# Layer 0 of a three-layer interaction network: six full K tiles and one rounded tile in the place of seven K tiles, with another order of the opening

### What does this kernel compute?

```python
# x: (1024, 39, 16); b batch, m and h fields, D columns, o units
prev = x
for k in range(3):                      # 39*39, 128*39, 128*39 rows of weights
    z = jnp.einsum('bmd,bhd->bdmh', x, prev).reshape(b, D, m * h)
    t = jnp.transpose(jnp.einsum('bdc,co->bdo', z, ws[k]) + bs[k], (0, 2, 1))
    t = t / jnp.sqrt(jnp.sum(t * t, axis=(-2, -1), keepdims=True))
    logit.append(t)
    prev = t
return jnp.sum(jnp.concatenate(logit, axis=1), axis=-1)
```

### What does the change do?

- Layer 0 has six K tiles of 128 rows: the 11 rows beside the 117 hold pairs of shifts 18 and 19 for 33 of the fields. The 12 pairs left (6 fields, 2 shifts) are laid in three copies at partitions 0, 32 and 64 of one tile of 76 rows and are done as low x high, high x high and high x low of rounded parts, in one rounded matmul. For that xa is loaded with three variants, and each tile has one more product, a rounding on ScalarE and a subtraction on GpSimd.
- The turns at which GpSimd makes the products and TensorE does the layer 0 matmuls move.
- In the opening, half of x is loaded on a semaphore of its own, the layer 1 weights are asked for only when all of tile 0's x is there, and the layer 2 weights reuse the same buffer, after tile 1's x. VectorE makes all six products of tile 0. Rounding the layer 1 weights goes between the steps of tile 0, and TensorE does matmuls on a tile of ones ahead of and between the first ones. ScalarE does a square root first of all.

```diff
-K0 = -(-SHIFTS // PER_K)
-LAST_K0 = (SHIFTS - PER_K * (K0 - 1)) * FIELDS
-K0_PARTS = [PER_K * FIELDS] * (K0 - 1) + [LAST_K0]
+
+
+
+K0 = SHIFTS // PER_K
+THREE = PER_K * FIELDS
+EXTRA = 128 - THREE
+LAST = PER_K * K0
+KS = K0 // 2
+REST = FIELDS - EXTRA * KS
+COPIES, RESTS = (0, 32, 64), 64 + 2 * REST
...
-Z0_FIRST = 4
+Z0_FIRST = K0
+X0_HALF = 3
+WARM_UPS = (46, 10, 8, 14)
 
 
 TURN1_AT, TURN2_AT = {15: 0, 25: 1}, 7
-LAYER0_AT = [6, 7, 9, 12, 17, 18, 21]
+LAYER0_AT, REST_AT = [6, 7, 9, 12, 17, 18], 12
+LAYER0_FIRST_AT, REST_FIRST_AT = [15, 16, 17, 18, 19, 20], 18
 FEATURES_AT, ROOT_AT = 31, 32
 SQUARE2_AT, LAYER1_AT, SQUARE0_AT, SQUARE1_AT, HIGH0_AT = 10, {15: 0, 26: 1}, 23, 27, 35
-ROUND2_AT = [2, 4, 6, 8, 10]
-Z0_AT = {0: (0, 1, 2), 5: (3,), 10: (4, 5), 15: (6,)}
+ROUND_FIRST_AT, ROUND2_AT = {1: 3, 3: 4}, [8, 10, 12, 14, 17]
+Z0_AT, Z0_FIRST_AT = {0: (0, 1, 2), 5: (3,), 10: (4, 5)}, {10: (0, 1, 2), 12: (3,), 14: (4,), 16: (5,)}
+REST_Z_AT, ROUND_Z_AT, LOW_Z_AT = 0, 4, 7
+REST_Z_FIRST_AT, ROUND_Z_FIRST_AT, LOW_Z_FIRST_AT = 9, 13, 15
...
-LOW2_AT = [14, 22, 28, 38, 66]
+LOW2_AT = [36, 44, 52, 60, 72]
+LOW_FIRST_AT, COLUMNS_FIRST_AT = {2: 2, 10: 3, 18: 4}, 6
...
-        xa = sb("xa", [128, ROWS])
+        xa = sb("xa", [128, KS, ROWS])
+        xsa = sb("xsa", [RESTS, ROWS])
+        xsb = sb("xsb", [RESTS, ROWS])
...
+        zr = sb("zr", [RESTS, ROWS], f32r)
...
-        ws = sb("ws", [128, 2, FIELDS, UNITS])
+        wsa = sb("wsa", [RESTS, UNITS])
+        wsb = sb("wsb", [RESTS, UNITS])
+        wr = sb("wr", [RESTS, UNITS], f32r)
+        ws = sb("ws", [128, FIELDS, UNITS])
...
+            def load_xa(i, done):
                 for r in range(PER_K):
-                    n = len(range(r, SHIFTS, PER_K))
-                    sp.dma_start(x0[r * FIELDS:(r + 1) * FIELDS, 0:n, :],
-                                 bass.AP(x2.tensor, r * NROWS + col,
-                                         [[NROWS, FIELDS], [PER_K * NROWS, n], [1, ROWS]])).then_inc(x0_loaded, 16)
+                    sp.dma_start(xa[r * FIELDS:(r + 1) * FIELDS, :, :],
+                                 bass.AP(x2.tensor, i * ROWS, [[NROWS, FIELDS], [0, KS], [1, ROWS]])).then_inc(done, 16)
+                sp.dma_start(xa[THREE:128, :, :],
+                             bass.AP(x2.tensor, i * ROWS, [[NROWS, EXTRA], [EXTRA * NROWS, KS], [1, ROWS]])
+                             ).then_inc(done, 16)
+
+            def load_x0(i, first, last, done):
+                n = last - first
+                for r in range(PER_K):
+                    sp.dma_start(x0[r * FIELDS:(r + 1) * FIELDS, first:last, :],
+                                 bass.AP(x2.tensor, (r + first * PER_K) * NROWS + i * ROWS,
+                                         [[NROWS, FIELDS], [PER_K * NROWS, n], [1, ROWS]])).then_inc(done, 16)
+
+            def load_extra(i, e, done):
+
+                sp.dma_start(x0[THREE:128, e::2, :],
+                             bass.AP(x2.tensor, (LAST + e) * NROWS + i * ROWS,
+                                     [[NROWS, EXTRA], [EXTRA * NROWS, KS], [1, ROWS]])).then_inc(done, 16)
+
+            def load_rest(i, done):
+                first = EXTRA * KS
+                for p in COPIES:
+                    sp.dma_start(xsa[p:p + 2 * REST, :],
+                                 bass.AP(x2.tensor, first * NROWS + i * ROWS, [[0, 2], [NROWS, REST], [1, ROWS]])
+                                 ).then_inc(done, 16)
+                    sp.dma_start(xsb[p:p + 2 * REST, :],
+                                 bass.AP(x2.tensor, (first + LAST) * NROWS + i * ROWS,
+                                         [[NROWS, 2], [NROWS, REST], [1, ROWS]])).then_inc(done, 16)
+
+            def load_x(i):
+                load_rest(i, x0_loaded)
+                load_xa(i, x0_loaded)
+                load_x0(i, 0, K0, x0_loaded)
+                load_extra(i, 0, x0_loaded)
+                load_extra(i, 1, x0_loaded)
...
+            load_xa(0, x0_first)
+            load_x0(0, 0, X0_HALF, x0_first)
+            load_extra(0, 0, x0_first)
+            load_extra(0, 1, x0_first)
+            load_x0(0, X0_HALF, K0, x0_loaded)
+            sp.wait_ge(rests_zeroed, 4)
+            load_rest(0, x0_loaded)
+            for p in COPIES:
+                sp.dma_start(wsa[p:p + 2 * REST, :], rest_of(w0a)).then_inc(ws_rest_loaded, 16)
+                sp.dma_start(wsb[p:p + 2 * REST, :], rest_of(w0b)).then_inc(ws_rest_loaded, 16)
...
+                    if k == 1:
+                        sp.wait_ge(wl_ready, n + 1)
+                    sp.dma_start(ws[:, a:b, :], w[:, a:b, :]).then_inc(ws_loaded[k][n], 16)
+
+            sp.wait_ge(x0_loaded, X0_REST)
             load_weights(0, w1)
             load_xrow(0)
-            sp.dma_start(identity[:], eye).then_inc(identity_loaded, 16)
+            sp.wait_ge(acc0_ready, 1)
+            load_x(1)
+            load_xrow(1)
...
-                p = K0_PARTS[j]
-                nc.gpsimd.tensor_tensor(x0[0:p, j, :], x0[0:p, j, :], xa[0:p, :], ALU.mult).then_inc(done, 1)
+                nc.gpsimd.tensor_tensor(x0[:, j, :], x0[:, j, :], xa[:, j // 2, :], ALU.mult).then_inc(done, 1)
+
+            def rest_product(i):
+                pool.wait_ge(x0_loaded, X0_REST + i * X0_DMAS)
+                nc.gpsimd.tensor_tensor(xsa[:], xsa[:], xsb[:], ALU.mult).then_inc(rest_ready, 1)
+
+            def rest_low(i):
+                pool.wait_ge(zr_rounded, i + 1)
+                low = slice(0, 2 * REST)
+                nc.gpsimd.tensor_tensor(zr[low, :], xsa[low, :], zr[low, :].bitcast(f32), ALU.subtract
+                                        ).then_inc(zr_ready, 1)
...
-            for j in range(Z0_FIRST, K0):
-                product0(j, z0_ready)
+            for t in (wsa, wsb, xsa, xsb):
+                nc.gpsimd.memset(t[:], 0.0).then_inc(rests_zeroed, 1)
+            pool.wait_ge(x0_first, X0_FIRST)
             for i in range(TILES):
                 for v in range(PAIRS):
                     for g in range(GROUPS):
                         n = v * GROUPS + g
-                        if n in Z0_AT and i + 1 < TILES:
-                            pool.wait_ge(x0_loaded, (i + 2) * X0_DMAS)
-                            for j in Z0_AT[n]:
+                        z0_at = Z0_AT if i > 0 else Z0_FIRST_AT
+                        if n == (REST_Z_AT if i > 0 else REST_Z_FIRST_AT) and i + 1 < TILES:
+                            rest_product(i + 1)
+                        if n == (LOW_Z_AT if i > 0 else LOW_Z_FIRST_AT) and i + 1 < TILES:
+                            rest_low(i + 1)
+                        if n in z0_at and i + 1 < TILES:
+                            pool.wait_ge(x0_loaded, X0_REST + (i + 1) * X0_DMAS)
+                            for j in z0_at[n]:
...
+            def round_rest(i):
+                act.wait_ge(rest_ready, i + 1)
+                wait(act, acc0_ready, i)
+                nc.scalar.activation(zr[:], xsa[:], ACT.Copy).then_inc(zr_rounded, 1)
...
+            act.wait_ge(ones_set, 1)
+            nc.scalar.activation(spare[:], ones[:, 0:1], ACT.Sqrt)
+            act.wait_ge(rest_weights, 1)
+            nc.scalar.activation(wr[:], wsa[:], ACT.Copy).then_inc(wr_rounded, 1)
+            round_rest(0)
             act.wait_ge(bias_loaded, 48)
-            for n in range(len(PARTS)):
-                round_weights(0, n)
             square0(0)
+            round_weights(0, 0)
             square_root(0)
+            round_weights(0, 1)
             high0(0)
+            round_weights(0, 2)
             for i in range(TILES):
                 for n in range(TURNS):
+                    if n == (ROUND_Z_AT if i > 0 else ROUND_Z_FIRST_AT) and i + 1 < TILES:
+                        round_rest(i + 1)
...
+            dve.wait_ge(x0_first, X0_FIRST)
+            for j in range(K0):
+                if j == X0_HALF:
+                    dve.wait_ge(x0_loaded, X0_REST)
+                    dve.wait_ge(rests_zeroed, 4)
+                    nc.vector.tensor_tensor(xsa[:], xsa[:], xsb[:], ALU.mult).then_inc(rest_ready, 1)
+                    dve.wait_ge(ws_rest_loaded, 2 * len(COPIES) * 16)
+                    nc.vector.tensor_tensor(wsa[:], wsa[:], wsb[:], ALU.add).then_inc(rest_weights, 1)
+                nc.vector.tensor_tensor(x0[:, j, :], x0[:, j, :], xa[:, j // 2, :], ALU.mult).then_inc(z0_first, 1)
+            low, last = slice(0, 2 * REST), slice(COPIES[2], RESTS)
+            dve.wait_ge(wr_rounded, 1)
+            nc.vector.tensor_tensor(wr[last, :], wsa[last, :], wr[last, :].bitcast(f32), ALU.subtract).then_inc(wr_ready, 1)
+            dve.wait_ge(zr_rounded, 1)
+            nc.vector.tensor_tensor(zr[low, :], xsa[low, :], zr[low, :].bitcast(f32), ALU.subtract).then_inc(zr_ready, 1)
 
             def low_weights(k, n):
                 dve.wait_ge(wh_ready, k * len(PARTS) + n + 1)
                 a, b = PARTS[n]
```

(123 more changed lines are left out.)

### Where does the old version spend its time?

How to read it: one execution, slowest core, us unless ns; L and a number is a source line. 1 busy time by engine, 2 the same in 40 slices (tenths; PEclk the granted TensorE clock), 3 DMA queues, 4 the chain that set the end, 5 groups by cost and what they waited for, 6 DMA issues and landing times. The chain is left out here.

```text
span 1995.9 us, 34490 instructions
## 1 busy us (share of the span) xinstructions
PE 1955.8 (98%) x8452; PEld 1545.7 (77%) x8452; DVE 1703.3 (85%) x5753; ACT 1550.5 (78%) x5326; POOL 1716.8 (86%) x1410
## 2 busy tenths in 40 slices
PE   4999999999999999999999999999999999999997
PEld 2777877777887778777777877787777777777886
DVE  5888988888888889888888888898888888888997
ACT  3777878777887778787778877787877788777886
POOL 1989888899888889888998888898889988888986
PEclk9999999999999999999999999999999999999999
DMA  7110111101111101111101111011111011110100
GB/s 197 38 37 6 41 41 40 38 21 23 40 41 38 39 5 41 40 41 38 23 21 40 41 38 38 7 40 41 40 38 25 19 40 41 38 40 6 40 2 2
DMA packets 52284, 71.09 MB, mean 36 GB/s; under 512 B 16353, under 2 KB 22098, under 8 KB 52082
## 3 DMA queue, kind: packets, MB, share of 16 engines
q1 hardware_dynamic: 52082, 68.89, 14.5%
HBM read 67.30 MB, written 1.57 MB: 35 GB/s over the span
## 5 line engine op out<-in xcount | busy, mean ns | idle before, releaser
L349 ACT ACTIVATE products<-inner,xrow 128x128 f32<-128x128 f32 x4992 | 1416.4, 375 | 392.4 <-PE inner L632 368.2
L501 DVE SCALAR_TENSOR_TENSOR part<-inner,xrow,part 128x128 f32<-128x128 f32 x4608 | 1281.1, 340 | 185.2 <-PE inner L632 179.3
L630 PE MATMUL inner<-wh,ph 128*128 128x512 f32 (+1 forms) x2560 | 1087.3, 425 | 3.9 <-DVE pl L432 3.9
L253 POOL TENSOR_TENSOR wide<-wide,products 128x512 f32<-128x512 f32 (+1 forms) x768 | 942.7, 1248 | 62.7 <-ACT products L349 55.2
L631 PE MATMUL inner<-wl,ph 128*128 128x512 f32 (+1 forms) x2560 | 987.7, 386 | 0.0
L632 PE MATMUL inner<-wh,pl 128*128 128x512 f32 (+1 forms) x2560 | 987.4, 386 | 0.0
L630 PEld LDWEIGHTS inner<-wh,ph 128*128 128x128 f32 x2560 | 481.1, 188 | 153.7 <-DVE part L501 42.5
L631 PEld LDWEIGHTS inner<-wl,ph 128*128 128x128 f32 x2560 | 482.0, 188 | 132.1 <-issue 52.2
L632 PEld LDWEIGHTS inner<-wh,pl 128*128 128x128 f32 x2560 | 481.0, 188 | 93.7
L253 POOL TENSOR_TENSOR wide<-products 128x512 f32<-128x512 f32 x256 | 330.5, 1297 | 157.6 <-ACT products L349 155.0
L240 POOL TENSOR_TENSOR x<-x,xa 117x512 f32<-117x512 f32 (+1 forms) x220 | 283.1, 1306 | 40.1 <-DMA x<-x 40.1
(11 more groups left out here) (33 smaller groups left out, 460.0 us busy)
## 6 DMA issues: line engine op xcount, KB each, us to landing
x<-x SPq DMA_DIRECT2D x64, 546.0 KB
x<-x SPq DMA_DIRECT2D x32, 468.0 KB
xa<-x SPq DMA_DIRECT2D x32, 234.0 KB
ws<-w SPq DMA_DIRECT2D x8, 512.0 KB, 14.8
xrow<-xr SPq DMA_DIRECT2D x32, 78.0 KB, 1.8
out<-outb SPq DMA_DIRECT2D x96, 16.0 KB, 1.5
ws<-w SPq DMA_DIRECT2D x2, 448.0 KB, 13.8
w0s<-w0a SPq DMA_DIRECT2D x1, 351.0 KB
```

The lines of the kernel that those rows point to most:

```text
L253: nc.gpsimd.tensor_tensor(sum_, before, products[:, (pair * GROUPS + g) % PRODUCT_SLOTS, cols], ALU.add).then_inc(adds, 1)
L349: ins = nc.scalar.activation(products[:, num % PRODUCT_SLOTS, cols], inner[POOL][num % ACT_SLOTS][:, cols], ACT.Copy, scale=xrow[i % 2][:, ...
L501: ins = nc.vector.scalar_tensor_tensor(to, source, scalar, sum_, ALU.mult, ALU.add)
L630: nc.tensor.matmul(to, ph[k][:, rows], high, start=True, stop=False)
```

### How fast was the old version?

| | before |
|---|---|
| median time | 1998.31 us |
| the profiled execution: its time, its span | 1997.68 us, 1995.9 us |
| busy share of the span: PE, DVE, ACT, POOL | 98%, 85%, 78%, 86% |
| mean granted TensorE clock, share of full speed | 0.996 |
| busy in the 62 us from 500 us: PE, DVE, ACT, POOL | 62.00, 53.34, 48.67, 54.37 us |
| the same GpSimd addition (the 384-wide one that closes the fourth pair) of two following tiles begins at | 500.63 and 561.52 us |
| DMA, first of 40 slices of the span and mean | 197 and 36 GB/s |

### What was predicted before the run?

The prediction took TensorE to bound the kernel where the change acts once per tile. From 1998.3 us it took 19.5 for 31 tiles and 5.5 for the opening, giving 1973.3; predicted 1973.5 us, range 1969 to 1981.

### Faster or slower?

The kernel now needs 0.86% less time.

| | before | after |
|---|---|---|
| median time | 1998.35 us (4 runs) | 1980.86 us (4 runs) |
| the profiled execution: time, span | 1997.68, 1995.9 us | 1980.57, 1978.8 us |
| ratio | | 0.9914, 95% interval 0.9898 to 0.9929 |
| first inner matmul of tile 0 starts | 36.73 us | 34.74 us |
| GpSimd's first output product (tile 0) | 101.55 us | 103.96 us |

The measured 1980.86 us lies 7.4 us above the forecast 1973.5, at the upper end of its range (1969 to 1981). Inner matmuls are the rounded ones of layers 1 and 2.

A forecast was written before the change was run, and what follows sets the result against it.

The forecast's parts named there:

- the opening: Before tile 0's inner matmuls: products start near 14 us instead of 20.55, first inner matmul near 31 instead of 36.73; 5.5 us net.
- the steady part: Each tile: one rounded matmul of 0.23 us replaces a float32 K tile of 0.86; 0.63 us less, 19.5 for 31 tiles.
- Rows in a tile don't enter: Layer 0 on TensorE: a float32 K tile takes 2 passes and costs 0.86 us, whatever its number of rows.
- would carry the added work in steady state: Each tile: POOL does eight operations of 1.27 us instead of seven, VectorE nothing more, ScalarE one copy of about 0.6 us.
- The way to slower: Every tile: ScalarE's rounding at turn 4 waits for POOL's first product, stopping TensorE some 1 us; about 2004 us; slower 0.02.
- Some of this goes to later weights: Opening: loading the weights later takes back some of the gain, leaving 5.5 us net; no size of its own was given.
- TensorE kept busy before it should save another 1 us: Opening: keeping TensorE busy before the first inner matmul should save another 1 us.
- took part of the opening's gain back: Opening: VectorE now makes all products but the small ones, so the first inner matmul was put near 31 us.

### Why the gain was 17.5 us and not 25

The forecast was 19.5 us from the 31 tiles in steady state and 5.5 us from the opening. The first came; of the second nothing came, and 2.4 us were lost. The main cause of the shortfall is the new order of work in tile 0: TensorE stood 3.4 us there behind a rounding that waited for a late weight load, and lost 2.6 us more to a low clock after it. Besides, the first inner matmul, though 2.0 us earlier than before, came 3.7 us later than forecast.

- The direction and the steady part were right. TensorE bounds each tile, and one rounded matmul in the place of two float32 passes was said to take 0.63 us off a tile, 19.5 us in all. Measured: 0.65 us per tile (60.905 to 60.255), 19.5 us over 30 tiles. A float32 matmul of the same 76 rows in its place, everything else kept, brought the distance back to 60.859 us, so all but 0.05 us of it is the matmul's kind. The forecast's "Rows in a tile don't enter" held for the 78 rows of before and for 76 and 128 now (0.86 us each); a float32 matmul of only 12 rows in this place cost 1.25 us instead of 0.86.
- That GpSimd, VectorE and ScalarE would carry the added work in steady state was right: TensorE stays busy 62.00 of 62 us. The way to slower, ScalarE waiting for GpSimd's first product in every tile, didn't come.
- The step that failed is the opening, said to bring 5.5 us net; it cost 2.4 us. (GpSimd's first output product, done once per tile, came at 103.96 us against 101.55.) It failed in two parts:
  - The first product was forecast near 14 us and the first inner matmul (the first of layer 1) near 31: measured 17.03 and 34.74. From the one to the other it took 17.7 us, where the forecast had 17, so most of the 3.7 us is the late start. (That 17.7 came so near is luck: a wait of 3.8 us that wasn't forecast and products that were cheaper than those of before about made up for each other.) Ahead of the first products there are now three variants of x in 128 rows (0.77 MB) where one had been 0.23 MB. The 0.53 MB more, at the 175 to 199 GB/s that the DMA moved between 4 and 16 us, make about 3 us; this is an estimate, and no run left the variants out. VectorE then stood 3.8 us for the last small loads before the second half of the products. Issuing these 6 to 7 us earlier from another queue didn't help: the second half came at 23.69 us instead of 22.73, and then waited for x.
  - "Some of this goes to later weights": this was the mis-sized term. The sum left about 1 us for it, and tile 0 took 69.22 us from its first inner matmul to the first output product instead of 64.82, with 0.6 us less to do for TensorE. That is 5 us.
- The main cause of these 5 us is the order in tile 0. The layer 2 weights share one buffer with those of layer 1, are asked for from 38.3 us on, behind tile 1's x, and the first lands at 51.3 us. ScalarE's rounding of them stands in its order at turn 8 of 40, so ScalarE, and through the two PSUM banks that it empties TensorE, stood still: TensorE for 3.4 us, and the 13 matmuls behind ran at the low clock for 2.6 us more. With a second wait of 1.7 us, for GpSimd's low part of the last pairs, this is 7.7 us; the kernel before had 3.7 of its own in this stretch, a wait of 1.9 us for a sum and about 1.8 us of slow matmuls at its start. So some 4 of the 5 us are named, and about 1 is spread over small waits.
- Putting the roundings three turns later took the wait for the load away and brought the transposes of turn 15 from 63.70 to 57.13 us; but then TensorE stood 3.8 us (1.7 before) for GpSimd's low part, and tile 0 became only 2.0 us shorter. Putting tile 1's layer 0 two to three turns later as well brought the stretch to 64.96 us, all of the loss but the 0.6 of layer 0, with the kernel at 0.9890 of the one before. The intervals of this (0.9873 to 0.9906) and of the change (0.9898 to 0.9929) just overlap, so that it is faster rests on the milestones (98.97 against 103.96 us). It gained 22.2 us against its own runs of the kernel before; what is still missing from 25 is about the 3 us by which the first inner matmul (34.0 us) is later than forecast.
- What TensorE still waits for in the middle of tile 0 is GpSimd's work: with both moved, GpSimd runs from 40 to 90 us without a gap over 0.2 us, and TensorE waits 1.4 us for one of its sums. Before the change it was the same from 46.1 us on (a wait of 1.9 us).
- "TensorE kept busy before it should save another 1 us": without the 78 matmuls on ones the kernel was at 0.9911 of the one before, the same within the interval, and the first output product came 1.5 us later. They do what they are meant to (with them the first inner matmuls start 0.23 us apart instead of 0.43), but the waits in tile 0 take most of it. By the thirteenth inner matmul they had brought 2.4 us (2.84 us from the first one instead of 5.26); that 1.5 of them were left, near the forecast 1, is in part luck.
- The forecast took part of the opening's gain back because VectorE now makes all six products. They cost 0.63 us each, where VectorE's four had cost 1.43 beside GpSimd, so six took 3.8 us and four had taken 5.7: nothing had to be taken back.

### What carries over to other kernels?

A steady gain can be read from the bounding engine alone, by distances between starts, and multiplies out almost exactly. An opening can't: follow each in-order engine through the first tile and ask for every wait in its queue when its load was issued and what lies ahead of that in the DMA queue; the same roundings cost a wait of 3.4 us from turn 8 on, where their load hadn't landed, and 0.4 us from turn 11 on. When such a wait is removed, look for the engine that has been busy all along: it takes back part of the gain.

### What did the runs show of the hardware?

- A VectorE product of two tiles in SBUF, 512 columns, took 0.63 us alone (three in 1.90 us) and 1.43 us (four in 5.72) where GpSimd was multiplying at the same time, in the opening of the kernel before. GpSimd's three products took 1.71 us each there (5.12 us) against 1.27 in steady state. The Trainium skill, "SBUF — State Buffer", section "Who interferes with whom", has it that a VectorE instruction with two SBUF inputs contends with a GpSimd instruction that reads SBUF; the two traces agree.
- A GpSimd product or difference of 512 columns takes 1.26 to 1.30 us in steady state whether it has 12, 76 or 128 rows.
- A float32 matmul of 12 rows among tiles of 128 cost 1.25 us; one of 76 rows 0.86. With 12 rows its weight load, and the next one, began only with their own matmuls (the loader stood 0.76 us before each), with 76 rows before them (0.24 us).
- TensorE's wait of 3.40 us was followed by 13 matmuls at half pace (granted clock 0.51 from 53.31 to 59.37 us), which nearly doubles its cost; slow matmuls followed the waits of 3.76 and 4.03 us too. Behind waits of 1.68 and 1.72 us the matmuls ran at full pace.
- While VectorE waited for small loads in the opening (20.0 to 22.7 us), the DMA engines were busy 13% and moved 48 GB/s, against 175 to 199 GB/s before: a load can be late while the engines as a whole are nearly idle.
